# Layer 0's cross attention on eight cores: a new order of products within each step, other banks, and an earlier place for the context loads

## The chip, the cores and the metric

The kernel runs on all 8 cores of one Trainium2 chip. Every core runs the same program by itself; no core waits for another in the stage that is changed. The metric is device time in microseconds (us) of the slowest core. A core has TensorE (PE in the profile, PEld for its weight loads), VectorE (DVE), ScalarE (ACT), GpSimd (POOL) and SyncE (SP), which issues the DMA transfers here.

## The reference

A decoder of four layers is computed for 8 sequences of 56 tokens of width 128, with a context of 1500 positions for each sequence. Each layer is self attention or a scan, cross attention to the context, and a feed-forward part. The change touches layer 0's cross attention only:

```python
x = x + _L0_xattn_ref(_layernorm(x, axis=-1), ctx_1024, L0_xattn_Wq, L0_xattn_Wkv, L0_xattn_Wout)
```

It has 8 heads of 16 in this layer. The 56 queries of a sequence and its 1500 keys are projected and turned by a rotary embedding, scores are queries by keys, a softmax runs over the 1500 keys, the weights are multiplied with the projected values, and the result goes through an output projection.

## The kernel before, in words

The stage handles one sequence at a time. It runs as a pipeline of steps b = -1 (the head) to 8, unrolled in the program, and in step b several sequences (slots) are in work at once:

- **Scores, exponentials and value sums of sequence b** (`score_unit`, `pv_unit`; L985 is the exponential on ScalarE). The 1500 keys are 12 blocks of 125 (KJ = 12). In slot m of a step TensorE does score product m, and in each odd slot the value sums of two earlier blocks.
- **Row maxima of sequence b+1** (`max_unit`, VectorE's reduction L1043). Twelve products of 500 columns, each followed by a reduction, spread over the slots by `X0_MAXIMA`. They use two PSUM banks in turn. At the end VectorE takes the maximum of the parts (L1061) and spreads it into a diagonal DG (L1065); one product, SH, turns that into a row, and ScalarE's L980 copies the row into the query stack of sequence b+1. No score of step b+1 can start before that copy, since the row is part of the product's operand and carries the shift of the softmax.
- **Values of sequence b+1**: products V0, V1, V2, and ScalarE's copies L689.
- **Keys of sequence b+3**: products K0, K1, K2 and their turned partners R0, R1, R2; VectorE multiplies each by the rotary table (L704), GpSimd adds the pair (L714), ScalarE makes the high f16 half (H, L693) and GpSimd the low half (L717).
- **Context halves of sequence b+4**: the context, transposed, is loaded in f32 into CXT (`load_ctxt`, L723); ScalarE casts the high f16 half (L685) and GpSimd subtracts for the low half (L711), in three chunks, U0 to U2. In the head the same is called T for slot 2 and U for slot 3. The products K, R and V read these halves.
- **G and N** are a Gram matrix of the context and its copy. Within the loop they are done only in the step that `G_SLOT` names, b = -1.
- **SP** runs, in each step: the load of the next context; `keep_keys` (L734, the key halves written to device memory, when GpSimd has finished H2); `stack_queries` (six small transfers, L823); `stack_keys` (three transfers, L802, the key halves read back in stacked form). One queue, in this order. The stacked keys of slot b+3 are first read by the first maximum product of step b+2.

What goes where in a step is written out by hand. `X0_PLAN` lists the 13 slots of a step, divided by `|`; `X0_HEAD` lists the 14 of the head; `X0_BANKS` gives each product its PSUM bank. `slots0` turns the plan into lists, and every engine walks the same lists, each in its own program order. Two tables shift entries for one engine: on ScalarE, V and H come one slot later (`ACT_LATE`), and on VectorE F comes three slots later. Within a slot ScalarE does T, U and SH first, then the exponential, then V and H. GpSimd does its entries in the order of the plan. The head has no shifts.

K, R and H are in work in steps b = -1 to 4, U in steps -1 to 3, V in steps 0 to 6. Steps 5 and 6 have scores, value sums, maxima and V; step 7 has scores and value sums only. F closes sequence b-1.

Of the kernel before, what the change touches and what calls it, by code (L numbers as in the profile page):

```python
# [16 lines left out]
B, S, D = 8, 56, 128  # L17
# [52 lines left out]
for _name, _n in SMALL:  # L70
# [14 lines left out]
HD0, G0, R0 = 16, 4, 32  # L85
# [1 line left out]
Q_HALF, K_HALF = (0, 0, 1), (0, 1, 0)  # L87
STACK0, SHIFTROW = 3 * R0, 96

X0_PLAN = "K0|R0|K1|R1|K2 H0|R2|V0 H1|V1|V2 H2|F0 U0|DG0 G0 G1 U1|G2 G3 U2|SH0 N0"  # L90

X0_HEAD = "T0 T1 T2|||K0|R0|K1|R1 H0|K2|R2 H1|Q0|G0 G1 G2 G3|DG0 N0|SH0 H2|Q1 U0 U1 U2"
HEAD_MAXIMA = (0, 2, 2, 1, 1, 1, 1, 1, 1, 2, 0, 0, 0, 0)

X0_BANKS = {"F0": 1, "K0": 7, "R0": 1, "K1": 2, "R1": 7, "K2": 1, "R2": 2, "G0": 7,
            "G1": 7, "G2": 7, "G3": 7, "V0": 7, "V1": 1, "V2": 2, "SH0": 2}

ACT_LATE, DVE_LATE = {"V": 1, "H": 1}, {"F": 3}
MAX_BANKS, SCORE_BANKS = (0, 5), (3, 4)

X0_MAXIMA = (1, 1, 1, 2, 1, 1, 1, 2, 1, 1, 0, 0, 0)
LAG = 2


# [15 lines left out]
def slots0(late=None):  # L120

    late = late or {}
    plan = [[] for _ in range(KJ + 1)]
    for s, uses in enumerate(X0_PLAN.split("|")):
        for use in uses.split():
# [17 lines left out]
def build(nc, small, big0, big1, ctx, ctxt, mrow, mcol, rope, pads, out, scratch):  # L143
# [5 lines left out]
    with es:  # L149
# [443 lines left out]
        def bank0(kind, c):  # L593
            return X0_BANKS.get(f"{kind}{c}")

# [124 lines left out]
        def load_ctxt(sp, slot):  # L720

            need(sp, "t_copied", 3 * slot)
            sp.dma_start(CXT, ctxt[slot]).then_inc(sem("ctxt_in"), 16)  # L723
# [65 lines left out]
        def lead0(b, late=None):  # L789

            plan = slots0(late)
            if b >= 0:
                return plan
            ends = [sum(HEAD_MAXIMA[:s]) for s in range(len(HEAD_MAXIMA) + 1)]
            return [(range(ends[s], ends[s + 1]), [(use[:-1], int(use[-1])) for use in uses.split()])
                    for s, uses in enumerate(X0_HEAD.split("|"))]

        def stack_keys(sp, slot):

            sp.wait_ge(sem(f"k_out{slot % 2}"), 16 * (slot // 2 + 1))  # L800
            for n in range(3):
                sp.dma_start(ks0(slot)[R0 * n:R0 * (n + 1)],  # L802
                             kscr[slot % 2, :, K_HALF[n], :].rearrange("(g p) n -> p g n", p=R0)
                             ).then_inc(sem(f"k_in{slot % 2}"), 16)
# [9 lines left out]
        def x0_sp(sp):  # L814

            def stack_queries(slot):

                for h in range(2):
                    for n in range(3):
                        r0 = R0 * n + HD0 * h  # L820
                        src = qscr[:, Q_HALF[n], slot * S:(slot + 1) * S].rearrange(
                            "(g h p) t -> h p g t", h=2, p=HD0)[h]
                        sp.dma_start(qs0(slot)[r0:r0 + HD0, :, h, 0:S], src).then_inc(sem(f"q_in{slot % 2}"), 16)  # L823

            def step(b, has_d, has_c, has_b):
                if b == -1:
                    load_ctxt(sp, 3)
                    sp.wait_ge(sem("x0_split"), 4)
                    sp.dma_start(qscr[:, :, 2 * S:T], QH[:, :, 2 * S:T]).then_inc(sem("scratch_out"), 16)
                    sp.wait_ge(sem("scratch_out"), 16 * 2)  # L830
                if has_b:
                    if 0 <= b < B - 4:
                        load_ctxt(sp, b + 4)
                    keep_keys(sp, b + 3)

                    need(sp, "s_ready", (b + 1) * KJ)
                    need(sp, "m_ready", 12 if b < 0 else 0)
                    stack_queries(b + 3)
                    stack_keys(sp, b + 3)
                if b == 5:  # L840
                    load_late(sp, 5)
                if b in (6, 7):
                    load_late(sp, b)
                if b in WIDE_LOADS and b <= B:
                    load_wide(sp, b)

            steps0(step)

        QUERY_BANKS = ((0, 1), (3, 4))
# [1792 lines left out]
```

## Time and profile before

| | before |
|---|---|
| median of 3 runs | 624.1 us (623.34 to 625.54) |
| the profiled execution's own time | 626.77 us |
| its span, the slowest core (core 4) | 624.8 us |
| the spans of all cores | 607.4 to 624.8 us |
| TensorE busy | 545.9 us (87%) |
| VectorE busy | 341.9 us (55%) |
| ScalarE busy | 331.9 us (53%) |
| GpSimd busy | 207.2 us (33%) |
| mean granted TensorE clock of core 4 | 0.905 |

The profile is of one execution. The page and the rows are of core 4 where no other core is named. A busy TensorE is not TensorE at its peak: a matrix product in the slow clock counts as busy too. So a stretch is best read by its length beside its granted clock, and an engine's row by the idle time in brackets, which says how long the engine sat idle before the instruction and what ended it. A group "x3" in a timeline is three instructions in a row. The steps are cut at the first score product of each step on TensorE.

### The profile page before, as it was taken

How to read it: one execution, taken by the hardware profiler on the slowest of the kernel's cores; microseconds unless marked ns; L12 is line 12 of the kernel's file. 1: busy time of each engine (PE TensorE's matmuls, PEld its weight loads, DVE VectorE, ACT ScalarE, POOL GpSimd, SP SyncE). 2: the span in 40 equal slices, each digit the busy share in tenths (PEclk: the TensorE clock that was granted, in tenths of full speed). 3: DMA queues.
4: the chain of work that ended last, by engine and by line, in shares of the span. 5: the costliest groups of instructions: out<-in, count | busy, mean ns of one | idle time of the engine just before them, and what ended most of it. 6: DMA issues, size and time to landing. Idle time of an engine off the chain costs nothing.

```text
span 624.8 us, 14121 instructions; the slowest of 8 cores (607.4 to 624.8 us)
## 1 busy us (share of the span) xinstructions
PE 545.9 (87%) x5969; PEld 363.6 (58%) x5969; DVE 341.9 (55%) x672; ACT 331.9 (53%) x629; POOL 207.2 (33%) x168
## 2 busy tenths in 40 slices
PE   3988998979888899899889689989788898898997
PEld 2334675536566577776367453437566677566565
DVE  1388523467666677513479234663573572753563
ACT  2222345235456656457968418987246465377373
POOL 1595313264545540752139941000135700000000
PEclk8587679788888989799999698999899998999999
DMA  8610126425654447336000030005320806200000
GB/s 254 220 52 2 50 63 160 129 93 140 176 123 138 127 97 199 154 96 287 0 3 2 1 98 35 2 0 229 142 99 1 102 2 79 25 2 2 2 2 3
DMA packets 14100, 52.97 MB, mean 85 GB/s; under 512 B 4428, under 2 KB 4684, under 8 KB 12886
## 3 DMA queue, kind: packets, MB, share of 16 engines
q1 hardware_dynamic: 14038, 52.07, 29.4%
q8 instruction: 47, 0.77, 0.5%
q14 instruction: 15, 0.12, 0.1%
HBM read 44.18 MB, written 7.89 MB: 83 GB/s over the span
## 4 chain that ended last, share of the span: by engine, by line
PE 52%; DVE 20%; ACT 14%; POOL 6%; issue 6%; DMA 2%; SPq 0%; ACTq 0%; DVEq 0%; POOLq 0%
PE PS L256 51%; POOL WB L1147 3%; DVE MX L2185 3%; POOL WB L1148 2%; DMA W<-small 2%; ACT R L1399 1%; ACT R L1407 1%; ACT RS L320 1%; ACT KS L1204 1%; DVE KS L704 1%; DVE PX L534 1%; DVE MX L1043 1%; ACT VA L689 1%; ACT KS L1202 1%; DVE Z L555 1%
## 5 line engine op out<-in xcount | busy, mean ns | idle before, releaser
L1043 DVE TENSOR_REDUCE MX<-PS 128x1 f32<-128x500 f32 x96 | 63.5, 673 | 24.3 <-PE PS L256 23.4
L256 PE MATMUL PS<-IDH 128*128 128x256 f16 x490 | 66.2, 278 | 0.0
L256 PEld LDWEIGHTS PS<-QS,KS 97*125 97x125 f16 (+1 forms) x480 | 45.4, 146 | 23.6 <-ACT QS L980 9.0
L256 PE MATMUL PS<-QS,KS 97*125 97x112 f16 (+1 forms) x480 | 49.3, 231 | 6.8 <-ACT QS L980 6.7
L256 PEld LDWEIGHTS PS<-IDH 128*128 128x128 f16 x490 | 47.7, 102 | 10.7 <-issue 3.0
L256 PE MATMUL PS<-KS,QS 96*128 96x500 f16 (+1 forms) x120 | 47.4, 409 | 4.6 <-DVE MX L1043 1.8
L714 POOL TENSOR_TENSOR KS<-KS 128x500 f32<-128x500 f32 x24 | 29.8, 1243 | 59.6 <-DVE KS L704 59.6
L256 PE MATMUL PS<-QS,WB 128*128 128x448 f16 (+1 forms) x240 | 45.9, 311 | 2.4 <-ACT QS L980 2.4
L704 DVE TENSOR_TENSOR KS<-PS,KS 128x500 f32<-128x500 f32 x48 | 31.8, 672 | 27.6 <-PE PS L256 27.6
L1890 POOL TENSOR_SCALAR WB<-WB 128x512 f32<-128x512 f32 x8 | 12.6, 1579 | 87.0 <-ACT DG L1878 64.5
L256 PE MATMUL PS<-R,WSO 128*128 128x500 f16 x126 | 38.8, 431 | 2.8 <-POOL R L711 2.6
L256 PE MATMUL PS<-KS 56*64 56x56 f32 (+3 forms) x616 | 31.3, 238 | 10.6 <-ACT KS L1430 3.7
L256 PEld LDWEIGHTS PS<-KS 64*64 64x64 f32 (+3 forms) x616 | 28.7, 150 | 17.4 <-ACT KS L1430 6.9
L256 PEld LDWEIGHTS PS<-QS,WB 128*128 128x128 f16 (+1 forms) x240 | 23.4, 118 | 24.4 <-issue 9.1
L717 POOL TENSOR_TENSOR R<-KS,R 128x500 f16<-128x500 f32 x24 | 27.3, 1138 | 28.8 <-ACT R L693 28.8
L2185 DVE TENSOR_REDUCE MX<-PS 128x1 f32<-128x500 f32 x48 | 30.3, 672 | 6.6 <-PE PS L256 6.4
L1147 POOL TENSOR_SCALAR WB<-WB 128x512 f32<-128x512 f32 x16 | 25.0, 1560 | 23.2 <-ACT WB L1140 23.2
L693 ACT ACTIVATE R<-KS 128x500 f16<-128x500 f32 x24 | 14.9, 621 | 32.6 <-POOL KS L714 32.5
L1226 DVE TENSOR_TENSOR KS<-KS 128x448 f16<-128x448 f32 x32 | 20.0, 644 | 17.1 <-ACT KS L1204 17.1
L256 PE MATMUL PS<-R 125*128 125x128 f32 (+2 forms) x202 | 28.7, 293 | 0.1
L256 PEld LDWEIGHTS PS<-R 125*128 125x128 f32 (+2 forms) x202 | 25.6, 199 | 4.8 <-issue 4.4
L312 ACT ACTIVATE SQ<-PS 128x224 f32<-128x224 f32 (+1 forms) x27 | 8.6, 321 | 35.1 <-PE PS L256 34.9
(375 smaller groups left out, 1200.6 us busy)
## 6 DMA issues: line engine op xcount, KB each, us to landing
KS<-k_halves SPq DMA_DIRECT2D x26, 375.0 KB, 5.7
k_halves<-R SPq DMA_DIRECT2D x10, 750.0 KB, 3.5
R<-ctxt SPq DMA_DIRECT2D x9, 750.0 KB, 7.9
R<-ctx SPq DMA_DIRECT2D x8, 750.0 KB
WB<-big SPq DMA_DIRECT2D x1, 4096.0 KB, 13.4
WB<-big SPq DMA_DIRECT2D x4, 1024.0 KB, 11.4
WB<-big SPq DMA_DIRECT2D x2, 1536.0 KB, 9.1
W<-small SPq DMA_DIRECT2D x1, 2280.5 KB, 12.0
```

Source lines behind the costliest of these rows:

```text
L256: return PE.matmul(out_, l, r, start=start, stop=stop, skip_group_check=skip)
L312: A.activation(part(name, SQ, h), centred(name, h), ACT.Square).then_inc(sem("square_ready"), 1)
L693: A.activation(KHL[:, 0, cut], KT[:, c, 0, :], ACT.Copy).then_inc(sem("k_high"), 1)
L704: V.tensor_tensor(KT[:, c, r, :], PS[:, n, 0:500], ROPE_K[:, r * SK + c * 500:r * SK + (c + 1) * 500], ALU.mult).then_inc(sem("k_free"), 1)
L714: G.tensor_tensor(KT[:, c, 0, :], KT[:, c, 0, :], KT[:, c, 1, :], ALU.add).then_inc(sem("k_whole"), 1)
L717: G.tensor_tensor(KHL[:, 1, cut], KT[:, c, 0, :], KHL[:, 0, cut], ALU.subtract).then_inc(sem("k_split"), 1)
L1043: V.tensor_reduce(MX[:, u1, c:c + 1], PS[:, MAX_BANKS[c % len(MAX_BANKS)], 0:500], AX.X, ALU.max).then_inc(sem("m_done"), 1)
L1147: link(pool, "pool_chain", G.tensor_scalar(raw, raw, SPLIT_GAIN, None, ALU.mult))
L1148: G.tensor_tensor(halves[:, 1], raw, halves[:, 0], ALU.subtract).then_inc(sem("proj_split"), 1)
L1226: V.tensor_tensor(HH[:, m % 4, 1, :], HW[:, m % 4, :], HH[:, m % 4, 0, :], ALU.subtract).then_inc(sem("l0f_low"), 1)
L1890: link(pool, "pool_chain", G.tensor_scalar(raw, raw, SPLIT_GAIN, None, ALU.mult))
L2185: V.tensor_reduce(MX[:, o, c:c + 1], PS[:, OWN_MAX_BANKS[c % 3], 0:500], AX.X, ALU.max).then_inc(sem("own_max"), 1)
```

## The change

The plan of a step is laid out anew. Values stand between the key products instead of behind them; the three U entries are spread, with U0 one slot earlier and U2 in the last slot, behind SH; H2 is one slot later; the two slots with a second maximum move from the fourth and the eighth to the third and the sixth; the G and N entries leave the plan of the loop. In the head, U0 comes four slots earlier and H2 one slot earlier, and U1 and U2 stay at the end. Each kind of product has one bank: K 7, R 1, V 2, SH 7. On SP, the context load is no longer the first of a step's transfers: the load for slot b+5 is issued between the stacked queries and the stacked keys of step b, where the load for slot b+4 was issued at the start of step b.

```diff
-X0_PLAN = "K0|R0|K1|R1|K2 H0|R2|V0 H1|V1|V2 H2|F0 U0|DG0 G0 G1 U1|G2 G3 U2|SH0 N0"
-
-X0_HEAD = "T0 T1 T2|||K0|R0|K1|R1 H0|K2|R2 H1|Q0|G0 G1 G2 G3|DG0 N0|SH0 H2|Q1 U0 U1 U2"
+X0_PLAN = "K0|R0|V0|K1 H0|R1|V1|K2 H1|R2|V2 U0|F0 H2|DG0 U1||SH0 U2"
+
+X0_HEAD = "T0 T1 T2|||K0|R0|K1|R1 H0|K2|R2 H1|Q0 U0|G0 G1 G2 G3|DG0 N0 H2|SH0|Q1 U1 U2"
 HEAD_MAXIMA = (0, 2, 2, 1, 1, 1, 1, 1, 1, 2, 0, 0, 0, 0)
 
-X0_BANKS = {"F0": 1, "K0": 7, "R0": 1, "K1": 2, "R1": 7, "K2": 1, "R2": 2, "G0": 7,
-            "G1": 7, "G2": 7, "G3": 7, "V0": 7, "V1": 1, "V2": 2, "SH0": 2}
+X0_BANKS = {"F0": 1, "K0": 7, "R0": 1, "K1": 7, "R1": 1, "K2": 7, "R2": 1, "G0": 7,
+            "G1": 7, "G2": 7, "G3": 7, "V0": 2, "V1": 2, "V2": 2, "SH0": 7}
...
-X0_MAXIMA = (1, 1, 1, 2, 1, 1, 1, 2, 1, 1, 0, 0, 0)
+X0_MAXIMA = (1, 1, 2, 1, 1, 2, 1, 1, 1, 1, 0, 0, 0)
...
                 if has_b:
-                    if 0 <= b < B - 4:
-                        load_ctxt(sp, b + 4)
                     keep_keys(sp, b + 3)
 
                     need(sp, "s_ready", (b + 1) * KJ)
                     need(sp, "m_ready", 12 if b < 0 else 0)
                     stack_queries(b + 3)
+                    if b < B - 5:
+                        load_ctxt(sp, b + 5)
                     stack_keys(sp, b + 3)
```

## Rows read from the trace of the kernel before

**Rows 1.** Stretches, core 4: us, length, busy (instructions), granted clock, DMA share, GB/s.

```profile
135.69:158.08 22.39, 17.75 (x275) 11.74 (x276) 13.04 (x22) 13.42 (x26) 12.82 (x12) 0.84 0.51 140
158.08:178.35 20.27, 17.36 (x315) 12.26 (x316) 12.95 (x23) 11.30 (x22) 10.37 (x10) 0.92 0.52 137
178.35:197.52 19.17, 17.30 (x315) 12.27 (x315) 12.95 (x23) 11.30 (x22) 10.36 (x10) 0.91 0.55 145
197.52:217.98 20.46, 17.55 (x316) 12.25 (x316) 13.12 (x23) 11.30 (x22) 10.37 (x10) 0.92 0.51 136
217.98:235.83 17.85, 17.29 (x316) 12.11 (x316) 12.98 (x23) 9.89 (x19) 9.02 (x8) 0.90 0.41 102
235.83:248.74 12.91, 12.17 (x297) 9.72 (x297) 9.10 (x17) 8.26 (x16) 0.00 (x0) 1.00 0.76 201
```

**Rows 2.** Stretches of core 5, steps 0 to 3; busy columns: PE PEld DVE ACT POOL.

```profile
129.37:151.56 22.19, 17.54 (x277) 11.83 (x278) 13.04 (x22) 13.43 (x26) 13.07 (x12) 0.83 0.52 146
151.56:171.78 20.22, 18.35 (x315) 12.54 (x314) 13.12 (x23) 11.30 (x22) 10.13 (x10) 0.85 0.50 132
171.78:189.40 17.62, 16.02 (x315) 11.46 (x315) 13.04 (x23) 11.31 (x22) 10.38 (x10) 1.00 0.58 158
189.40:207.77 18.37, 16.01 (x315) 11.44 (x315) 12.95 (x23) 11.30 (x22) 10.37 (x10) 1.00 0.57 151
```

**Rows 3.** Timeline of core 5, end of step 2: start, length, instruction [idle before <-releaser].

```profile
184.80 0.62 ACT L685 ACTIVATE R<-R 128x500 f16<-128x500 f32 x1
185.31 0.55 ACT L985 ACTIVATE SQ<-PS 125x448 f32<-125x448 f32 x1
...
185.71 0.69 DVE L1065 TENSOR_TENSOR DG<-IDH,MM 128x512 f16<-128x512 f16 x1
...
186.21 0.64 ACT L693 ACTIVATE R<-KS 128x500 f16<-128x500 f32 x1
...
186.72 0.64 ACT L685 ACTIVATE R<-R 128x500 f16<-128x500 f32 x1
...
187.65 0.65 ACT L685 ACTIVATE R<-R 128x500 f16<-128x500 f32 x1
...
188.76 0.59 ACT L980 ACTIVATE QS<-PS 1x512 f16<-1x512 f32 x1
...
189.40 0.44 PE L256 MATMUL PS<-QS,KS 97*125 97x112 f16 x4 [1.06 <-ACT QS L980]
```

**Rows 4.** Timeline of core 4, TensorE after a stop: steps 1, 3 and 5.

```profile
171.56 0.62 PE L256 MATMUL PS<-WSO,WB 128*125 128x128 f16 x8 [1.04 <-issue]
...
197.52 0.44 PE L256 MATMUL PS<-QS,KS 97*125 97x112 f16 x4 [1.87 <-ACT QS L980]
...
235.83 0.44 PE L256 MATMUL PS<-QS,WB 97*125 97x112 f16 x4 [0.56 <-ACT QS L980]
```

**Rows 5.** Timeline of core 4, the head's end and the start of step 0.

```profile
132.70 1.14 POOL L717 TENSOR_TENSOR R<-KS,R 128x500 f16<-128x500 f32 x1
...
133.99 0.28 ACT L696 ACTIVATE GC<-PS 128x128 f32<-128x128 f32 x1 [2.94 <-PE PS L256]
...
136.19 1.62 ACT L685 ACTIVATE R<-R 128x500 f16<-128x500 f32 x3
...
138.72 0.57 PE L256 MATMUL PS<-R,WSO 128*128 128x500 f16 x1 [2.60 <-POOL R L711]
```

**Rows 6.** Landing of L723's loads issued at 161.9 us and at 123.7 us, core 4.

```profile
DMA to landing us min/median/max: 9.6/9.6/9.6
...
DMA to landing us min/median/max: 4.3/4.3/4.3
```

**Rows 7.** Timeline of VectorE, core 4, in layer 0's feed-forward part: L1495 twice.

```profile
330.84 1.00 DVE L1495 TENSOR_TENSOR R<-R,RD 128x448 f32<-128x448 f32 x1
...
335.29 0.62 DVE L1495 TENSOR_TENSOR R<-R,RD 128x448 f32<-128x448 f32 x1
```

## The prediction before the change was built

> **What bounds the kernel now.** I read four views in this order: the page's slices, to find the stage; the table of stretches cut at each step's first score product; the timelines of ScalarE, VectorE and TensorE over one step; and the landings of the loads. The changed stage is layer 0's cross attention, a head (b = -1) and steps b = 0 to 8, from about 120 to 277 us. Nothing but its end and its own loads ties it to what follows, whose first loads and products wait for its result, so a microsecond saved in it should be a microsecond of the whole. In the rows the reader is to look at the length of a step beside its granted clock. Core 4, the slowest, needs 22.39, 20.27, 19.17, 20.46 and 17.85 us for b = 0 to 4, at a mean clock of 0.84 to 0.92, where 1.00 is TensorE's 2.4 GHz and 0.50 its 1.2 GHz [rows 1]. Core 5 shows what a step with a full clock costs: 17.62 us for b = 2 [rows 2]. So a step has a clean price and something on top.
>
> The clean price is set at the step's end by ScalarE [rows 3]. From exponential 9 (185.31) on it has its queue full: V2's copy, H2 (186.21), U1 (186.72), exponential 10, U2 (187.65), exponential 11, then the shift row (188.76), and only then may TensorE begin the next score product (189.40). That is 4.09 us, in which a cast of 500 columns takes one place of 0.51 us (186.21 to 186.72). U0 (184.80) stands in the same way ahead of exponential 9. Meanwhile TensorE has nothing left: it waits 1.06 us here for the shift row, and 1.87 us on core 4 at 197.52; in b = 4, whose plan has no U casts, 0.56 us [rows 3, 4].
>
> On top come three things. After the long waits the clock falls: b = 2 of core 4 differs from core 5's clean one by 19.17 - 17.62 = 1.55 us and has no hole. After 0.56 us the next step ran at 1.00 throughout, and after 1.06 us so did core 5's b = 3 [rows 1, 2, 4]. Second, in b = 1 (and alike in b = 3) TensorE stops 1.04 us for "issue" [rows 4]. Third, in step 0 TensorE waits 2.60 us for GpSimd's L711, the low half of the context of slot 3, because its casts (136.19) stand on ScalarE behind the shift row and H2 [rows 5].
>
> **Part by part.** The G and N entries removed from the plan do nothing in steps b >= 0, since G_SLOT holds only the head: nothing. K, R, V and the shift row get one bank per kind; each new user comes at least two slots after the reader of the old one: nothing, and were a reader a slot late, a product would wait at most that slot's remainder.
>
> *U2 behind the shift row.* One cast of 0.51 us leaves the queue ahead of it. *U0 one slot earlier* stands behind exponential 7, where ScalarE waits for TensorE anyway: what it cost exponential 9 is between 0 and 0.51; I take 0.3. *H2 one slot later* stays ahead of the shift row and costs nothing more where U2 has left. It needs R2's sum, which GpSimd has by then with about 1.1 us to spare by the same queue arithmetic. Together -0.8 us in each of b = 0 to 3.
>
> *The double maxima* go to slots 2 and 5, beside value products, and K and R now lie in slots 0 to 7. VectorE is busy 13.04 of 17.62 us [rows 2], and in slots 1 to 3 it meets K0, maximum 1, R0, the copy of the sums and maxima 2 and 3 in one run; TensorE's maximum 4 needs maximum 2 read. The cost is between 0 and 0.6 (one VectorE operation of that size, the 0.62 of [rows 7]); from its queue I take 0.3 per step in b = 0 to 4. So a clean step goes from 17.62 to 17.1.
>
> *b = 4* had no U to lose, and its H2 now stands between exponentials 10 and 11: between 0 and +0.51, I take +0.4, near the cast's own place because exponential 10 was followed at once by 11.
>
> *b = 5 and 6* have only values, maxima and scores. TensorE's idle time there is 12.91 - 12.17 = 0.74 us [rows 1], partly waiting for reductions between values that used to stand in three neighbouring slots. A gain between 0 and 0.74 each; I take 0.4.
>
> *The head.* U0 goes to slot 9 of the head. ScalarE is idle there until 133.99 (2.94 us) [rows 5], and slot 3's load, issued at 123.7, has landed 4.3 us later [rows 6]. GpSimd's subtraction of this size takes 1.14, and it is free at 132.70 + 1.14 = 133.84 [rows 5]: U0's low half is done at about 135.0, while K0 of step 0 comes behind score 0, which starts at 135.69 [rows 1]. The wait of 2.60 is gone. What is late next is U1, needed in slot 3, some 4 us later: covered.
>
> *SyncE.* The load of slot b+5 is issued after six query stacks, ahead of three key stacks, so about 3.7 us into the next step: now it is 161.9 - 158.08 = 3.8 [rows 1, 6], and what it gains by its new place it loses because H2 falls later against the step's end. Its wait is for U2's low half on GpSimd (two subtractions after H2's, some 2.2 us into the next step): the queue comes later than that. Behind it wait stack_keys and everything of SyncE's next step. First the row: this load took 9.6 us to land when it was issued behind three key stacks, and 4.3 alone [rows 6]. It now lands at 8 to 9 us of the step and U0 asks near 11.6. The keys are late instead, by the 3.5 us or so that the context takes. They are asked for only a step later, so I cost this at nothing; the third rival is what it costs if that cover goes. The Trainium skill, "DMA: Bandwidth & Descriptors", section "Queues, rings and completion order", says that each DMA engine consumes one issuer's descriptors in ring order; by that rule the keys do pay what the context gains. The 9.6 against 4.3 us agree.
>
> *The clock.* The remaining wait for the shift row is about 1.87 - 0.8 = 1.1 us, near the 1.06 after which core 5 kept its clock and far from 1.87. Of the 1.55 us after a long wait I leave 0.5, between 0 (after 1.06) and 1.55 (after 1.87).
>
> **Sum for core 4**, before to after: b = 0, 22.39 to 17.1 + 1.0 (half of the slow clock that is left when 17.62 and 2.60 are taken from it): -4.3. b = 1, 20.27 to 17.1 + 1.04 + 0.5: -1.6. b = 2, 19.17 to 17.6: -1.6. b = 3, as b = 1: -1.8. b = 4, -1.05 clock + 0.4 + 0.3: -0.35. b = 5 and 6: -0.8. Together -10.4 of the profiled 626.8 us, 616.4. Core 5 by the same terms [rows 2]: -4.1, -2.3, -0.5, -0.5, -0.35, -0.8, which is -8.5. The median of the runs, 624.1, lies 2.7 under the profiled execution, so its slowest core carried less slow clock. I take the mean of the two sums, -9.5: **614.6 us**.
>
> **Rivals.** *The clock does not return.* If the shorter wait still costs the full 1.55 (and step 0 its 2.2), the sum loses 1.2 + 4 x 1.05 = 5.4: 620.0. For it: core 5 lost clock in b = 1 too, 20.22 at 0.85 [rows 2]. Against: the step behind 1.06 us.
>
> *Holes grow.* TensorE's "issue" stop came with loads in flight, and these now run as late or later in the step. If each of b = 0 to 4 had one of 2 us, that is 10 - 2.1 = +7.9: 622.5, within 0.3% (which is about what a measurement can tell from no change).
>
> *Stacked keys late: slower.* In b = 1 of core 4 all loads had landed at 161.9 + 9.6 = 171.5, or 13.4 us after the step's first score at 158.08 [rows 1, 6]. H2's low half, and with it the first transfer, now falls 0.51 (H2's slot) + 0.8 (the step's end) = 1.3 us later against the step, so the keys, last now, land near 14.7. The next step's first maximum wants them some 1.5 us before the step's end of 17.1, at 15.6, and the score behind it at 16.9. From 16.9 on each microsecond is lost whole, at five steps' ends. At 19.9 it is 15 us: 614.6 + 15 = 629.6. Against it: 2.2 us of room on this core.
>
> *VectorE held by GpSimd.* The diagonal L1065 (185.71, two inputs in SBUF) used to fall where GpSimd was idle; now U0's low half runs there. In the trace an L1495 of the same kind took 1.00 us against 0.62 when GpSimd worked beside it [rows 7], +0.38, and the diagonal has about 1 us before the shift row notices. Were it held until three GpSimd operations in a row are through, the row would be some 0.4 us late in four steps: 616.2. The Trainium skill, "SBUF — State Buffer", section "Who interferes with whom", says that a VectorE instruction with two SBUF inputs contends with a GpSimd one that reads SBUF and that the loser is blocked for the whole instruction; by that rule it is this rival, while the row shows only 0.38.
>
> **Chances.** Forecast 0.66, clock 0.16, VectorE held 0.05, holes 0.07, keys late 0.06. Faster by over 0.3%: 0.66 + 0.16 + 0.05 = 0.87; within: 0.07; slower: 0.06. The low end is every open term at its good end: slow clock gone (-3.0), no VectorE stall (-1.5), the rest -1: 609.0. The high end takes in the clock rival and VectorE's other bound (+1.5): 621.5.
>
> **What would show it.** In the profile after: no wait of TensorE for L711 in step 0; L980 straight behind exponential 11, and behind it two L685 in the head and one in b = 0 to 3; waits for L980 near 1.1 us; clean steps near 17.1 us; a clock of 0.95 or more in steps 1 to 4; the context landing before 9 us of the step. Wrong would be: a first maximum that waits for k_halves' transfer, H2 waiting for L714, TensorE waiting for L1043 in slot 3 by more than 0.6 us, or a clock below 0.92 behind waits of 1.1 us.

## The result and the profile after

The changed kernel takes 620.0 us (median of 7 runs, 618.58 to 623.25) against 624.1 us (7 runs, 622.03 to 625.73) of the kernel before on the same chip: the ratio is 0.9936, 95% interval 0.9907 to 0.9965. It is faster by 4.1 us where 9.5 were forecast. The direction was right and the time lies inside the range, but less than half of the gain came.

| | after |
|---|---|
| the profiled execution's own time | 623.25 us |
| its span, the slowest core (core 1) | 621.2 us |
| the spans of all cores | 607.1 to 621.2 us |
| TensorE, VectorE, ScalarE, GpSimd busy, core 1 | 552.2, 344.4, 333.3, 208.0 us |
| mean granted TensorE clock of core 4 | 0.944 |

In this execution cores 0 and 1 ran the whole stage at a granted clock of 0.81, which no core of the kernel before shows; so the rows below are of core 4, and means over the cores are of the others, called undisturbed, here and in the experiments.

Stretches of core 4 from one step's first score product to the next, steps 0 to 6; columns as in [rows 1], to which the first six lines answer:

```profile
133.06:151.79 18.73, 16.05 (x275) 11.30 (x276) 12.86 (x23) 11.99 (x24) 10.72 (x10) 0.93 0.62 157
151.79:172.99 21.20, 18.06 (x317) 12.50 (x316) 14.32 (x24) 11.37 (x23) 10.19 (x9) 0.90 0.48 131
172.99:190.17 17.18, 16.04 (x316) 11.51 (x316) 13.64 (x23) 11.53 (x23) 10.34 (x10) 1.00 0.64 162
190.17:207.34 17.17, 15.98 (x315) 11.50 (x315) 13.90 (x24) 11.52 (x23) 10.33 (x10) 1.00 0.59 161
207.34:224.35 17.01, 15.91 (x315) 11.42 (x315) 13.12 (x24) 10.60 (x20) 9.23 (x9) 1.00 0.49 118
224.35:237.07 12.72, 11.93 (x298) 9.83 (x298) 8.95 (x16) 8.15 (x16) 0.11 (x1) 1.00 0.77 203
237.07:252.87 15.80, 13.48 (x298) 10.85 (x297) 10.04 (x17) 8.18 (x16) 10.22 (x10) 0.89 0.44 176
```

Steps 2 to 4 are as forecast: 17.18, 17.17 and 17.01 us at a full clock. Step 0 still takes 18.73 us, and step 1 takes 21.20 us, longer than the 20.27 of [rows 1].

The end of step 2 on core 4, from the timeline (start, length, instruction, idle before):

```profile
187.18 1.14 POOL L711 TENSOR_TENSOR R<-R 128x500 f16<-128x500 f32 x1
187.28 1.59 DVE L1065 TENSOR_TENSOR DG<-IDH,MM 128x512 f16<-128x512 f16 x1
...
187.50 0.62 ACT L685 ACTIVATE R<-R 128x500 f16<-128x500 f32 x1
...
188.01 0.55 ACT L985 ACTIVATE RS<-PS 125x448 f32<-125x448 f32 x1
...
188.44 0.63 ACT L693 ACTIVATE R<-KS 128x500 f16<-128x500 f32 x1
...
188.94 0.56 ACT L985 ACTIVATE PX<-PS 125x448 f32<-125x448 f32 x1
189.01 0.38 PE L256 MATMUL PS<-DG,SEL 128*128 128x512 f16 x1 [0.45 <-DVE DG L1065]
...
189.53 0.59 ACT L980 ACTIVATE QS<-PS 1x512 f16<-1x512 f32 x1
...
190.14 0.62 ACT L685 ACTIVATE R<-R 128x500 f16<-128x500 f32 x1
...
190.17 0.44 PE L256 MATMUL PS<-QS,KS 97*125 97x112 f16 x4 [0.50 <-ACT QS L980]
```

The shift row (L980) now stands straight behind exponential 11 (188.94), and U2's cast (190.14) behind the row; TensorE waits 0.50 us for it, against 1.06 in [rows 3] and 1.87 in [rows 4].

Step 0, SyncE's queue on core 4 (start, length of the issue, transfer):

```profile
134.16 0.64 SPq L829 DMA_DIRECT2D q_halves<-QH  x1
136.65 0.35 SPq L734 DMA_DIRECT2D k_halves<-R  x1
137.04 3.28 SPq L823 DMA_DIRECT2D QS<-q_halves  x6
140.37 0.42 SPq L723 DMA_DIRECT2D R<-ctxt  x1
140.84 2.09 SPq L802 DMA_DIRECT2D WB<-k_halves  x3
```

The chain of work that ended last in the same step, in order of time (start, length, what):

```profile
140.37 6.71 DMA R<-ctxt
...
147.10 0.02 ACT R L685
...
147.63 0.54 ACT XC L985
...
148.21 2.25 PE PS L256 x41
150.46 0.97 issue
151.42 3.65 PE PS L256 x30
```

The load L723 of slot 4's context is issued at 140.37, which is 140.37 - 133.06 = 7.3 us after score 0, and takes 6.71 us to land. ScalarE stands at U0's cast until 147.10; exponential 8 (147.63) is behind it, and TensorE behind that. The 0.97 us at 150.46, named "issue", end 0.1 us after the last of the three stacked keys has landed: issued at 142.50, it takes 8.8 us and lands at 151.3. So the keys were late as well. The wait of 2.60 us for L711 of [rows 5] is gone. Of the six undisturbed cores five wait 1.8 to 3.3 us for this load on ScalarE, and core 6 0.87.

The head's end on core 4 (start, length, instruction, idle before):

```profile
130.19 1.13 POOL L711 TENSOR_TENSOR R<-R 128x500 f16<-128x500 f32 x1
130.19 1.68 DVE L1065 TENSOR_TENSOR DG<-IDH,MM 128x512 f16<-128x512 f16 x1
...
131.27 1.58 POOL L717 TENSOR_TENSOR R<-KS,R 128x500 f16<-128x500 f32 x1
131.79 1.43 DVE L1026 TENSOR_TENSOR Z<-Z,UM 128x336 f32<-128x336 f32 x1
...
132.01 0.38 PE L256 MATMUL PS<-DG,SEL 128*128 128x512 f16 x1 [1.66 <-DVE DG L1065]
```

GpSimd's low half of U0, new at this place, starts together with VectorE's diagonal, and the diagonal takes 1.68 us; in the kernel before it takes 0.69 here on all eight cores, and TensorE waits 0.68 for it. So the head is 1.0 us longer than it was, on every core. VectorE's next instruction, the addition for the queries (L1026), takes 1.43 us beside GpSimd's low half of H2, against 0.50 before.

TensorE on core 4 where it had stood still, later in the stage:

```profile
166.76 0.29 PE L256 MATMUL PS<-SQ,VA 125*17 125x56 f32 x7 [1.96 <-issue]
...
207.34 0.44 PE L256 MATMUL PS<-QS,KS 97*125 97x112 f16 x4 [0.55 <-ACT QS L980]
224.35 0.44 PE L256 MATMUL PS<-QS,WB 97*125 97x112 f16 x4 [0.91 <-ACT QS L980]
236.86 0.37 PE L256 MATMUL PS<-KS,QS 96*128 96x500 f16 x1 [0.79 <-issue]
239.84 0.24 PE L256 MATMUL PS<-RS,VA 125*17 125x56 f32 x3 [1.64 <-issue]
```

The stop of step 1, 1.04 us in [rows 4], is now 1.96 us (166.76); that of step 3 is gone on this core. The 0.79 us at the end of step 5 are stacked keys again: the last, issued at 230.16, takes 6.6 us and lands at 236.77.

### The profile page after: what moved, and what is told of

It is laid out like the page before. It is cut to its first block, busy times and chain, and to the rows that moved or that the text cites. A ratio compares the mean times of both kernels' runs of the same rounds, so it can differ in the third digit from the quotient of the medians.

```text
span 621.2 us, 14121 instructions; the slowest of 8 cores (607.1 to 621.2 us)
## 1 busy us (share of the span) xinstructions
PE 552.2 (89%) x5969; PEld 368.1 (59%) x5969; DVE 344.4 (55%) x672; ACT 333.3 (54%) x629; POOL 208.0 (33%) x168
## 4 chain that ended last, share of the span: by engine, by line
PE 54%; DVE 19%; ACT 12%; issue 5%; POOL 5%; DMA 5%; SPq 0%; ACTq 0%; DVEq 0%; POOLq 0%
PE PS L256 53%; POOL WB L1147 2%; DVE MX L2185 2%; DMA W<-small 2%; POOL WB L1148 2%; DMA WB<-k_halves 1%; ACT R L1399 1%; ACT R L1407 1%; ACT RS L320 1%; DVE KS L704 1%; DVE MX L1043 1%; ACT KS L1204 1%; DMA k_halves<-R 1%; DVE PX L534 1%; DVE PX L549 1%
## 5 line engine op out<-in xcount | busy, mean ns | idle before, releaser
L1043 DVE TENSOR_REDUCE MX<-PS 128x1 f32<-128x500 f32 x96 | 63.3, 673 | 22.5 <-PE PS L256 22.4
L256 PE MATMUL PS<-IDH 128*128 128x256 f16 x490 | 68.9, 286 | 0.0
L256 PEld LDWEIGHTS PS<-QS,KS 97*125 97x125 f16 (+1 forms) x480 | 45.9, 147 | 19.5 <-ACT QS L980 4.7
L256 PEld LDWEIGHTS PS<-IDH 128*128 128x128 f16 x490 | 49.0, 105 | 12.0 <-issue 3.0
L256 PE MATMUL PS<-KS,QS 96*128 96x500 f16 (+1 forms) x120 | 48.7, 417 | 3.7 <-DVE QS L2180 1.7
L256 PEld LDWEIGHTS PS<-KS 64*64 64x64 f32 (+3 forms) x616 | 28.0, 150 | 17.7 <-ACT KS L1430 6.8
L1147 POOL TENSOR_SCALAR WB<-WB 128x512 f32<-128x512 f32 x16 | 25.0, 1560 | 20.9 <-ACT WB L1140 20.9
L1226 DVE TENSOR_TENSOR KS<-KS 128x448 f16<-128x448 f32 x32 | 19.5, 623 | 17.7 <-ACT KS L1204 17.7
```

Of the source, the lines that this page charges most:

```text
L256: return PE.matmul(out_, l, r, start=start, stop=stop, skip_group_check=skip)
L1043: V.tensor_reduce(MX[:, u1, c:c + 1], PS[:, MAX_BANKS[c % len(MAX_BANKS)], 0:500], AX.X, ALU.max).then_inc(sem("m_done"), 1)
L1147: link(pool, "pool_chain", G.tensor_scalar(raw, raw, SPLIT_GAIN, None, ALU.mult))
L1226: V.tensor_tensor(HH[:, m % 4, 1, :], HW[:, m % 4, :], HH[:, m % 4, 0, :], ALU.subtract).then_inc(sem("l0f_low"), 1)
```

## The experiments

Each ran beside the kernel before on the same chip, and a ratio is to be read with its interval, since not all ran on one chip. The stage is the time from score 0 to the start of the output projection's sum (L1075), as a mean over the cores of one profiled execution. A longer head is not in it.

| kernel | ratio to before (95%) | steps 0, 1, 2, 3 (us) | stage (us) |
|---|---|---|---|
| before | 1 | 22.4, 20.2, 19.0, 19.6 | 138.3 |
| changed | 0.9936 (0.9907 to 0.9965) | 19.1, 21.1, 17.6, 17.3 | 133.0 |
| changed, again (e5) | 0.9898 (0.9842 to 0.9954) | 19.2, 21.2, 17.8, 17.5 | 133.3 |
| layout, old loads (e1) | 1.0047 (0.9999 to 1.0096) | 22.6, 21.2, 20.6, 20.6 | 143.5 |
| loads, old layout (e2) | 0.9962 (0.9900 to 1.0023) | 21.9, 21.2, 19.5, 20.0 | 139.4 |
| first load early (e3) | 0.9845 (0.9774 to 0.9916) | 17.4, 17.5, 17.4, 18.0 | 127.3 |
| the same again (e11) | 0.9861 (0.9800 to 0.9921) | 17.8, 18.2, 17.5, 17.3 | 129.4 |
| new head alone (e7) | 1.0022 (0.9985 to 1.0059) | 23.0, 20.6, 19.3, 20.0 | 139.0 |
| new head, first load early (e12) | 0.9916 (0.9873 to 0.9960) | 18.2, 20.0, 19.1, 20.1 | 134.1 |
| U2 ahead of the row (e4) | 0.9949 (0.9883 to 1.0016) | 19.9, 22.4, 18.6, 20.3 | 139.6 |
| e3, old products (e8) | 0.9925 (0.9895 to 0.9956) | 18.3, 19.1, 19.2, 19.5 | 133.7 |
| e3, H2 early (e6) | 0.9893 (0.9844 to 0.9942) | 18.2, 19.3, 17.7, 19.8 | 132.0 |
| e6, keys later (e9) | 0.9853 (0.9801 to 0.9905) | 17.9, 18.0, 17.8, 17.6 | 128.4 |
| e3, weights later (e10) | 0.9873 (0.9794 to 0.9952) | 18.1, 18.9, 18.0, 18.1 | 128.1 |
| e3, U0 behind H2 in the head (e13) | 0.9830 (0.9775 to 0.9885) | 19.4, 18.8, 18.1, 18.3 | 132.9 |
| all repairs (e14) | 0.9792 (0.9743 to 0.9841) | 19.2, 17.8, 17.8, 17.6 | 126.1 |

The theory is that the change does to a step what was forecast, and that the gain is lost because the first context load lands late, with the clock falling behind the stop. The rivals lay the missing gain on the order of the step itself, or on TensorE's stops for "issue".

**The two parts alone.** e1 is the changed kernel with SyncE's old order:

```diff
+                    if 0 <= b < B - 4:
+                        load_ctxt(sp, b + 4)
                     keep_keys(sp, b + 3)
...
                     stack_queries(b + 3)
-                    if b < B - 5:
-                        load_ctxt(sp, b + 5)
                     stack_keys(sp, b + 3)
```

> The changed kernel with SyncE's old order: the context load for slot b+4 is again the first transfer of step b, behind the key stacks of the step before. Theory A (the new layout needs the new loads): U0 asks at about 11.6 us of a step and the context lands at 12.5 to 13, so ScalarE waits for R<-ctxt by 1 to 2 us in each of steps 0 to 3, and the clock falls behind it: 622 to 625 us. Rival B (the place of the load does not matter): 620 us as the changed kernel, no wait of L685 in steps 1 to 3.

e2 is the opposite, the kernel before with that part of the change alone.

> The kernel before with SyncE's new order alone. Theory A: the context is there in every step from 1 on, so the waits of 1.3 to 1.9 us that L685 had on cores 1, 3 and 6 go, the rest stays (2.60 us of the head, 1.5 us and more for the shift row, slow clock): 622 to 624 us. Rival C (the loads are the whole gain): 620 us.

Neither gains anything that can be told from no change. In e1 it is plain who waits. The view of core 4 has the context loads of four steps, who waited for them (us, times), and how long they took to land (us):

```profile
  ACT R L685: 13.5, 3
  ACT WB L685: 2.8, 1
...
DMA to landing us min/median/max: 7.1/9.3/11.2
```

The casts, spread and earlier in the step, wait 16.3 us in four steps for loads issued behind the stacked keys (10.7 to 15.5 us on the other cores). That the layout needs the new load place was right; the size was not. e1 was expected at 622 to 625 us, about the time of the kernel before, and takes 629.75 where that kernel takes 626.79 on the same chip; its stage is 5 us longer. In e2 the context lands earlier, and the waits of 1.3 to 1.9 us that three cores had for it are gone, as expected. But U0's cast still stands at 13 us of a step or later, and the stage is not shorter.

**The first load early.** e3 takes the one load that the head issues ahead of the query stacks; all others stay:

```diff
                     keep_keys(sp, b + 3)
+                    if b < 0:
+                        load_ctxt(sp, b + 5)
...
                     stack_queries(b + 3)
-                    if b < B - 5:
+                    if 0 <= b < B - 5:
                         load_ctxt(sp, b + 5)
```

> The changed kernel, but in the head the context load for slot 4 is issued straight behind keep_keys, ahead of the six query stacks, 3.3 us earlier. Theory A (what is missing is the late context of slot 4 and the slow clock that its stop brings): L685 waits under 0.5 us in step 0, step 0 comes to 17.2 to 17.8 us, step 1 keeps its clock and comes to 18 to 19, and the time is 615 to 617 us. Rival D (the stop only moves on, to the key stacks of slot 2 at step 0's end or to a hole for issue): step 0 and 1 together still take 38 to 40 us, 619 to 621 us.

Core 4, steps 0 to 4, columns as above:

```profile
127.73:144.66 16.93, 15.29 (x276) 10.81 (x276) 14.01 (x24) 11.95 (x24) 10.54 (x9) 1.00 0.65 173
144.66:161.84 17.18, 15.99 (x316) 11.50 (x316) 14.14 (x24) 11.54 (x23) 10.35 (x10) 1.00 0.62 161
161.84:179.01 17.17, 15.98 (x315) 11.49 (x315) 13.86 (x24) 11.54 (x23) 10.34 (x10) 1.00 0.63 162
179.01:196.19 17.18, 15.98 (x315) 11.50 (x315) 13.87 (x24) 11.55 (x23) 10.35 (x10) 1.00 0.59 161
196.19:213.21 17.02, 15.92 (x316) 11.43 (x316) 13.13 (x24) 10.61 (x20) 9.24 (x9) 1.00 0.45 118
```

The load is issued 3.9 us into step 0 and lands at 10.2 us, and nobody waits for it on this core. Step 1 comes back with step 0: at 17.18 us it has a full clock and no stop for "issue". One load moved in SyncE's program brings the stage from 133.0 to 127.3 us. The ratio to the kernel before, 0.9845, is a gain of 0.0155 x 626.79 = 9.7 us, about what was forecast for the change as it stood. e5 and e11 repeat the changed kernel and e3 on other chips:

> The changed kernel once more, unchanged, so that the next three stand against it on one chip. Theory A (the first context load, of batch 4, is issued 8 us after the first score and lands too late, which costs some 2 us in step 0 and, through the clock, 3 to 4 us in step 1): the ratio to the kernel before is 0.992 to 0.995, step 0 is 17.4 to 19.8 us and step 1 20 to 22.7 us, while steps 2 to 4 stand at 17.2, 17.2 and 16.9 us on cores at full clock. Rival D (step 1's loss comes from the new order of the step itself or from fetching, not from the load): the same numbers here, but then the run with the first load early on another chip owed its gain to that chip, and this kernel would be at 0.985 on some chips too.

> The changed kernel with the first context load early once more, for the next chip. Theory A (the late first load is what the change lost): step 0 is 16.4 to 18.2 us, step 1 17.2 us on most cores, the stage from the first score to the output projection 124 to 128 us against 132 to 133.5 us of the changed kernel, the ratio to the kernel before 0.982 to 0.988. Rival D (its gain was the chip's): the ratio is 0.989 or more.

e11's ratio is a gain of 8.7 us (0.0139 x 626.06), and its stage of 129.4 us is a little over the 124 to 128 expected. e5's ratio, 0.9898, misses the 0.992 to 0.995 expected of it, though its interval takes that in; its steps 0 and 1 came as expected. The intervals of e5 and e11 overlap, so the ratios alone do not prove the difference. The steps show it: 0 and 1 together take 40.4 us in e5 and 36.0 in e11. The rival that step 1's loss lies in the order of the step falls, since e3 has the same order.

**The head.** e7 is the kernel before with the changed `X0_HEAD` alone.

> The kernel before with the new head alone: U0 stands with Q0 and H2 with N0, while the steps, the banks and SyncE's order are the old ones. Theory H (the 2.60 us that PE waits for the third half in step 0 come from the head, and the slow clock of step 0 follows them): the wait goes, step 0 falls from 20.9 to 17.5 to 18.5 us, and the ratio is 0.993 to 0.997. Rival N (the wait returns elsewhere: context of batch 4 or the stacked keys of batch 3 are late instead): step 0 keeps 20 us or more and the ratio is 0.998 to 1.002.

It gains nothing, and the trace says why; timeline of core 5, step 0 (score 0 at 134.03):

```profile
143.62 0.43 SPq L723 DMA_DIRECT2D R<-ctxt  x1
...
153.80 0.62 ACT L685 ACTIVATE R<-R 128x500 f16<-128x500 f32 x1 [5.61 <-DMA R<-ctxt]
...
154.90 0.67 PE L256 MATMUL PS<-QS,KS 97*125 97x112 f16 x4 [5.30 <-ACT SQ L985]
```

The wait of 2.60 us for L711 has become one of 5.30 us later in the step. SyncE writes the queries (L829) 1.1 us after score 0 instead of 0.2, since VectorE's addition for them (L1026) is held as above, and the keys, the stacks and the load come behind that: the load is issued at 143.62 - 134.03 = 9.6 us and lands just before 153.80, while U0, earlier now, asks 5.61 us before. e12 adds to e7 the early first load of e3 (and drops the old one of step 0).

> The kernel before with the new head and, besides, the first context load straight behind the head's write of the keys. Without the load the new head alone gained nothing: PE stopped for 5 us in slot 10 of step 0 because context of batch 4 landed late. Theory A: that stop goes, step 0 is 17.0 to 18.6 us (20.9 in the kernel before, 22.6 with the head alone), step 1 20 us or somewhat less, the ratio 0.992 to 0.996, which is what the head was forecast to give. Rival N (some other wait takes its place, the third half of the keys or the stacked loads): step 0 is 20 us or more and the ratio 0.998 to 1.002.

Step 0 falls from 22.4 to 18.2 us, 4.2 us, and the ratio is 0.9916. So the forecast of -4.3 for b = 0 was what the head gives when the context is there; the longer head takes 1.0 of it back. The ratio is a gain of 0.0084 x 626.06 = 5.3 us (2.5 to 8.0), and 4.2 - 1.0 = 3.2 us lies in that interval.

**U2 and the products.** e4 puts U2 back ahead of the shift row:

```diff
-... U1||SH0 U2"
+... U1|U2|SH0"
```

> The changed kernel with U2 back in slot 11, ahead of the shift row. Theory A (one cast ahead of the shift row costs its place and, by the longer wait, the clock): the wait for L980 grows by 0.5 to about 1.3 us, clean steps 1 to 3 from 17.2 to 17.7, and of them some lose 1.5 us more by the clock: 623 to 625 us. Rival E (the clock does not hang on this wait): 2 us more, 622 us, steps 2 and 3 at a clock of 1.00 as in the changed kernel.

TensorE's waits for the row grow to these, core 0 at the end of steps 1 and 2:

```profile
172.80 0.44 PE L256 MATMUL PS<-QS,WB 97*125 97x112 f16 x4 [1.27 <-ACT QS L980]
190.63 0.44 PE L256 MATMUL PS<-QS,KS 97*125 97x112 f16 x4 [1.21 <-ACT QS L980]
```

Its step 2 takes 17.83 us at a full clock instead of 17.18: U2's place is worth 0.65 us, near the 0.51 put down for it. Of the clock e4 says less than it was to say: step 2 keeps 1.00 on five of the six undisturbed cores, step 3 on two. By its ratio the whole cannot be told from the changed kernel.

e8 is e3 with the old order of the products, their banks and their maxima:

```diff
-X0_PLAN = "K0|R0|V0|K1 H0|R1|V1|K2 H1|R2|V2 U0|...
+X0_PLAN = "K0|R0|K1|R1|K2 H0|R2|V0 H1|V1|V2 U0|...
```

> The changed kernel with the first context load early, but with the old order of the products (K0 R0 K1 R1 K2 R2 V0 V1 V2) with its banks and maxima; context halves, the last one behind the shift row, head and loads stay new. Theory M (the clean step is won by the last context half behind the shift row; values between key products only add the 0.36 us stall on VectorE): the clean step is 16.8 to 17.2 us and the ratio 0.982 to 0.986, no worse than with values between the key products. Rival V (the spread of key and value products is what makes room for the halves): the clean step is 17.5 us or more and the ratio 0.988 to 0.993.

Here the expectation was half right. A clean step takes 16.8 us (16.82 on cores 4, 5 and 7), so values between key products, with their banks and maxima, cost 17.18 - 16.82 = 0.36 us, about the stall of VectorE that was put at 0.3. But the whole did not come out better than e3: TensorE waits 1.07 us for the row at the end of a clean step instead of 0.55, "issue" stops of 0.8 to 2.2 us came back in steps 1 to 3 on most cores, and the clock fell behind them. What the new order seems to buy is not a shorter clean step but fewer steps that are not clean. The wait of 1.07 us alone did not cost the clock: with it ahead, step 4 of e8 ran at 1.00 on all six undisturbed cores, and in e9 below, step 2 did on all eight and step 4 on seven.

**H2, the keys and the stops for issue.** e6 takes e3 and makes H2 in slot 8 instead of slot 9, so that the keys leave earlier.

> The changed kernel with the first context load early (as in the earlier run of that name) and, besides, the third key half H2 made one slot earlier, with slot 8 instead of slot 9. Theory K (in step 5 the stacked keys of the last batch come late because H2, and with it the write of the keys and the stacked loads behind it, comes 14 to 15 us into the step): keys land 1 to 2 us earlier, step 5 falls from 12.9 to 12.4 us, step 4 stays at 16.9 us, and the ratio is 0.981 to 0.984. Rival S (ScalarE has no room in slot 8, and a later H2 was free): the clean steps grow from 17.18 to 17.4 us or more, and the ratio is 0.986 to 0.990.

Step 4 gets 0.2 us shorter (16.8 instead of 17.0), step 5 does not gain (13.05 against 12.97), and steps 1 and 3 lose 1.8 us each. TensorE on core 5:

```profile
162.40 0.29 PE L256 MATMUL PS<-SQ,VA 125*17 125x56 f32 x7 [1.87 <-issue]
...
199.92 0.57 PE L256 MATMUL PS<-SQ,VA 125*17 125x56 f32 x13 [2.46 <-issue]
```

Stops of over 0.35 us stood at this place (slots 7 to 8) on 1 core in step 1 and on 2 in step 3 of e3, and stand on 8 and 7 cores of e6. Against e3 nothing but H2's slot is changed; the stacked keys are issued 1 us earlier for it. e9 keeps H2 where e6 has it and takes that 1 us back:

```diff
+                    if 0 <= b < 4:
+                        sp.wait_ge(sem("v_ready"), 3 * (b + 2) + 1)
                     stack_keys(sp, b + 3)
```

> The kernel with H2 one slot earlier (and the first load early), but SyncE waits for the first value product of the step before it issues the stacked keys, in steps 1 to 4, so that these loads start about 1 us later, as they do with H2 in its place. In that kernel PE stood still at slots 7 to 8 of steps 1 and 3 (0.4 to 3.1 us, no releaser but issue) on nearly all cores, while with H2 in its place there was nothing on five of eight cores or more. Theory T (such a hole opens where transfers were issued more than some 6 us ahead of that place in the program and are still under way): the holes go on most cores, steps 1 and 3 fall from 19.4 and 19.8 us to 17.3 to 17.8 us, the stage from the first score to the output projection from 130.9 us to 125 to 127 us, the ratio is 0.981 to 0.986. Rival S (H2's place on ScalarE, or the length of the program, makes the holes): they stay, the stage is 130 us or more and the ratio 0.988 to 0.992.

The stops are gone, on all 8 cores in step 1 and on 6 of 8 in step 3, and the stage falls from 132.0 to 128.4 us, where 125 to 127 was expected. So at these two places it is the moment of the transfers that makes them, not ScalarE's order. At a third, slot 10 of step 2, six cores of e9 stop for 0.5 to 1.1 us, where three did in e3 and four in e6: there the later keys are no cure. What TensorE waits for is in the table of DMA queues (packets, MB, share of 16 engines). The changed kernel, core 4, between 163.9 and 164.0 us:

```profile
q8 instruction: 1, 0.02, 82.6%
```

One packet of instructions starts here, behind the stacked keys, and takes 0.826 x 16 x 0.1 = 1.32 us, to about 165.3; TensorE goes on at 166.76, some 1.5 us later. That the packet is of TensorE's program the row does not say, but the stops do. In the 14 traces of the two kernels and e1 to e12 there are 220 stops of over 0.35 us at three places (slot 8 of steps 1 and 3, slot 2 of step 6), and 219 of them end 1.2 to 1.7 us after the end of such a packet. By chance it would be about one in fifteen: some 17 packets come in the 130 us or so from score 0 to the last step, and a window of 0.5 us behind each covers 8.5 of them. In all 16 traces, slot 10 of step 2 has 67 stops, and 63 fit.

e10 asks the same of step 6, where the load of the projection's weights is under way, and holds that load back until nine score products of step 5 are done, so that it is issued 8.3 us into the step instead of 5.9 to 6.7:

```diff
+                if b == 4:
+                    sp.wait_ge(sem("s_ready"), 5 * KJ + 9)
                 if b in WIDE_LOADS and b <= B:
```

> The kernel with the first load early, and the load of the projection's weights (issued 5.5 to 6.2 us into step 5, landing 12 us later) held until the tenth score product of step 5. Theory T (the hole of 0.4 to 1.9 us in step 6, and the slow clock behind it, come from this transfer being under way): the hole shrinks to under 0.4 us, step 6 falls from 15.2 to 13.5 to 14.2 us, and as GpSimd's splits of these weights end 3 to 4 us later and had some 3 us of room, the whole is 0 to 1.5 us shorter than without the delay. Rival P (the hole does not hang on the transfer): it stays, and the output projection comes 0 to 2 us later.

Step 6 of core 7, which took 15.91 us in e3 (228.08 to 243.99):

```profile
229.81:242.17 12.36, 11.68 (x298) 9.58 (x297) 9.79 (x17) 8.15 (x16) 8.32 (x7) 1.00 0.44 176
```

The stop is gone on all 8 cores though the load lands hardly later (16.9 to 19.2 us into step 5, 16.8 to 18.8 in e3), and the mean of step 6 falls from 15.1 us in e3 and 15.9 in e11 to 13.1. The whole kernel is not measurably shorter than e11 on the same chip (0.9873 and 0.9861). Stops in steps 1 and 3 came back on four or five cores, as the table shows in those steps. GpSimd's splits of the weights, too, now end behind the start of the output projection's sum on seven cores (at 254.28 against 253.69 on core 7), and in e3 on one. How much of the 2 to 3 us each takes is open.

**The head's diagonal, and all repairs.** e13 is e3 with U0 behind H2 in the head, so that GpSimd idles beside the diagonal:

```diff
-... H1|Q0 U0|G0 G1 G2 G3|DG0 N0 H2|SH0|Q1 U1 U2"
+... H1|Q0|G0 G1 G2 G3|DG0 N0 H2 U0|SH0|Q1 U1 U2"
```

> The changed kernel with the first load early, and U0 in the head in the slot of the diagonal, behind H2, so that GpSimd does H2's low half first and idles while VectorE makes the diagonal. Theory G (GpSimd's instruction beside it holds the diagonal): in the head the diagonal takes 0.69 us again instead of 1.68, TensorE waits some 0.7 us for it instead of 1.66, the shift row of the head comes 1.0 us earlier against the rotation L1018 before it; the first key product may wait 0 to 0.5 us for U0's low half, so the whole gains 0.5 to 1 us over the first load early alone, a ratio of 0.983 to 0.986. Rival N (the head's length comes from the other moves in it): the shift row does not come earlier, and the ratio is that of the first load early alone or worse for the wait at the first key product.

The head's end and the start of step 0, core 4:

```profile
128.65 0.69 DVE L1067 TENSOR_TENSOR DG<-IDH,MM 128x512 f16<-128x512 f16 x1
...
129.49 0.38 PE L256 MATMUL PS<-DG,SEL 128*128 128x512 f16 x1 [0.68 <-DVE DG L1067]
...
132.16 1.10 PE L256 MATMUL PS<-R,WSO 128*128 128x500 f16 x3 [1.19 <-POOL R L711]
```

The diagonal (L1067 here, two lines further down) is back at 0.69 us and TensorE's wait at 0.68, with that one instruction of GpSimd moved: it is the cause. But the first key product now waits 1.19 us for U0, where at most 0.5 was expected, and step 0 is 2.0 us longer than in e3, at a clock of 0.91 or less on all cores. GpSimd's later halves also stand beside VectorE's halving of the queries now: its cast takes 1.24 us (0.34 in the kernel before), its subtraction 1.32 (0.51), and the queries' write goes out 1.9 us after score 0. By the ratio the whole is as good as e3 or better; the intervals overlap.

e14 puts e9, e10 and e13 together.

> All repairs in one kernel: first load early, H2 one slot earlier with the stacked keys later, the projection's weights later, and U0 behind H2 in the head. Theory: they lie in different stretches and add up: head 1.0 us shorter, steps 0 to 4 at 16.5 to 17.8 us, step 6 at 12.4 to 13.2 us on most cores, the stage 124 to 126.5 us, the ratio 0.978 to 0.984. Rival: what one gains the next waits for (GpSimd's splits of the weights end the stage, stops move to other places): the ratio is 0.984 to 0.988, as with the first load early alone.

It takes 612.1 us against 623.4 of the kernel before: 0.9792, the best of all. Step 6 falls to 12.7 us on average, the stage takes 126.1 us, and of the stops in steps 1, 3 and 6 one is left, on one core in step 3. In slot 10 of step 2 six cores still stop, for 0.6 to 1.4 us. The repairs add up, though step 0, at 19.2 us, still pays for U0, and GpSimd's splits end behind the start of the output projection's sum on seven cores, as in e10.

## Why the prediction was wrong

The mean over the cores, before to after, against the sum for core 4:

| step | forecast | measured |
|---|---|---|
| b = 0 | -4.3 | 22.4 to 19.1: -3.3 |
| b = 1 | -1.6 | 20.2 to 21.1: +0.9 |
| b = 2 | -1.6 | 19.0 to 17.6: -1.5 |
| b = 3 | -1.8 | 19.6 to 17.3: -2.3 |
| b = 4 | -0.35 | 17.5 to 17.0: -0.4 |
| b = 5 and 6 | -0.8 | 27.9 to 29.1: +1.2 |
| the head | none | +1.0 |

- **SyncE: the step that failed.** "It now lands at 8 to 9 us of the step and U0 asks near 11.6." U0 does ask at 11.7 us of a clean step, and in steps 1 to 3 the load is issued at 3.3 to 4.8 us and lands at 8.4 to 11.4 us, with nobody waiting. But the first load is issued by the head's end, where SyncE has the query halves' write and the keys ahead of it. In the kernel before it was issued there 143.47 - 135.69 = 7.8 us after score 0 on core 4; the new place makes that 7.3, not 3.7, and it lands at 13.3 to 15.2 us on the undisturbed cores. I took the steady step's queue for all steps and did not walk that of step 0. So step 0 still pays 1.7 us of the 5.0 that it can gain (17.4 in e3).
- **The head, a term that was left out.** "U0's low half is done at about 135.0" was costed as if GpSimd's time were free, and it falls on the diagonal's. That is +1.0 us in the head. The low half of H2 behind it holds VectorE's L1026 as well (1.43 us instead of 0.50), so the queries' write goes out 0.9 us later after score 0, and the load behind it too: in e2, which has the old head, the load is issued at 6.2 to 6.4 us on most cores. With the head's +1.0 the stage's -5.3 becomes -4.3, beside the 4.1 us measured.
- **Step 1, the larger part of the miss: its clock and its stop.** The 0.5 us of slow clock that I left in b = 1 was left for the wait at the step's end. Behind the stop of 1.32 us in step 0 of core 4 the granted clock fell to 0.50, the lower level of 1.2 GHz, from 149.1 to 155.9 us, and it fell likewise on all six undisturbed cores; later in step 1 the "issue" stop was 1.96 us, where the sum has 1.04. On this core that leaves 21.20 - 17.18 - 1.96 = 2.06 us for the slow clock, where the sum has 0.5. With the load early both went (e3, 17.18 us; a stop is left on one core). How the late load makes the stop of step 1 longer is argued from e6 and e9, where moved transfers do so, and not shown for this load by itself.
- **Keys late, costed at nothing.** The rival was priced for five steps' ends; it came at two. At the end of step 0 the keys are behind the late load, 0.97 us on core 4. At the end of step 5 the first maximum waits 0.8 to 2.4 us on the six undisturbed cores, where it waited 0.2 to 0.7 on seven cores before; e3 has it too, 0.6 to 1.9 us on seven. H2's later slot would explain it, but e6, which made H2 earlier, did not cure it (0.6 to 1.8 us), so what lengthened it is open.
- **b = 5 and 6.** No gain of 0.4 each is seen. In step 6 the "issue" stop, 0.7 to 1.7 us before and 0 to 1.6 after, hides whatever there was, and e10 shows that step 6 has 2 us to give once it is gone.
- **The clean step held.** 17.18 us where 17.1 was forecast, from -0.65 for U2 (put at -0.51) and +0.36 for VectorE (put at +0.3); what is left is -0.15 for U0 and the rest (put at -0.3). In b = 4 a step at full clock went from 16.31 to 17.01 us, the +0.4 and +0.3 of the sum.
- **The waits for L980 and the clock behind them held.** 0.50 to 0.91 us on core 4 in steps 2 to 5 (0.4 to 1.1 on the six cores) where 1.1 was forecast, and a clock of 1.00 in steps 2 to 4 on all six undisturbed cores. The first rival, that the clock stays away, is refuted for these steps: 0.5 us in b = 2 and 3 was too careful.
- **The wait for L711 went**, and step 0 gives the 4.2 us if the load is early (e12); without it, nothing (e7).
- **VectorE held by GpSimd: a rival that came true elsewhere.** In the steps, where I looked for it, the diagonal takes 1.59 us (187.28 above) instead of 0.69 [rows 3], ends 0.55 us after GpSimd's L711 does (188.32), and costs nothing, but only just: the product behind it (189.01) is through at 189.39, 0.1 us before exponential 11 lets the shift row go. In the head the same costs 1.0 us. I had sized it by the 0.38 of [rows 7], and read those wrongly: the L1495 of 0.62 us had GpSimd beside it as well, begun 0.10 us after it (L1148, 335.39), and there GpSimd took longer, 1.55 us against 1.16 at 332.32. The one of 1.00 us lay wholly within a GpSimd instruction (L1147, 330.75, 1.49 us) and was held for less than all of it; why is open. The Trainium skill, "SBUF — State Buffer", section "Who interferes with whom", speaks of an exclusive lock between these two engines; the 1.59 and 1.68 us agree, the 1.00 of [rows 7] does not show it in full.

## What to carry to other kernels

A transfer that is moved in a loop is issued for the first time in the prologue, behind other transfers than in the loop: walk that queue by itself, and ask for the moment of its first user. A stop of one or two microseconds cost about two more in the clock of the next step here, so the part of a change that repairs the first stop can be worth as much as the rest. Where TensorE stops at the same place of its program on every core and the profile names only "issue", look for an instruction packet among the data transfers under way, and move those transfers by a microsecond or two.

## What was not expected of the hardware

TensorE's program seems to come in the packets of 0.02 MB that the table counts on the 16 DMA engines with the data; its 11938 instructions are most of the 14121 of a core. Where stacked keys or weights were under way at the wrong moment TensorE stood still for 0.4 to 3.1 us. The Trainium skill, "Runtime: NRT & Kernel Launch", section "Instruction fetch mechanics", tells of blocks of 16 KiB that the engine's sequencer fetches by a DMA queue of its own while it runs the block before, at a cost that is mostly hidden. The size agrees with the 0.02 MB of the row; that the cost is mostly hidden does not hold here, where e9 and e10 take such stops away by moving data alone.

The granted clock of 0.81 is neither of the two levels that the kernel before shows. In the profiled executions it came on two cores of a die at a time (cores 0 and 1 of the changed kernel, e2 and e8, 6 and 7 of e1, 4 and 5 of e4), for the whole stage, while the other two cores of that die ran at 1.00 between their falls.
